# First image's sums joined by a matmul, first strip in two pieces of rows, output projection for four tiles at once

**Profile.** One profiled execution on the slowest core, in us unless ns is written; L12 is line 12 of the kernel. 1 busy time (PEld: TensorE's weight loads), 2 busy tenths in 40 slices (PEclk: granted clock), 3 DMA queues, 4 the chain that ended last, 5 costly groups with the idle time before them and its releaser, 6 DMA issues.

```text
span 860.3 us, 32550 instructions
## 1 busy us (share of the span) xinstructions
PE 818.8 (95%) x12850; PEld 665.4 (77%) x12850; DVE 616.5 (72%) x1198; ACT 579.9 (67%) x1154; POOL 264.7 (31%) x335
## 2 busy tenths in 40 slices
PE   1379999999999999999999999999999999999997
PEld 0258888888788888888888888878888888888886
DVE  6657877788787876778777776777766777667543
ACT  3246677666767777776776777677777767777664
POOL 1223224343334322243223422222222222232221
PEclk9969999999999999999999999999999999999999
DMA  7695446554445655544565555556565555655521
GB/s 268 139 252 153 116 114 144 126 131 114 114 116 115 145 123 126 118 117 105 116 139 134 126 132 144 135 129 154 136 153 148 132 129 133 160 133 147 134 77 51
DMA packets 65505, 115.66 MB, mean 134 GB/s; under 512 B 15874, under 2 KB 17066, under 8 KB 64970
## 3 DMA queue, kind: packets, MB, share of 16 engines
q1 hardware_dynamic: 62470, 109.71, 51.9%
q0 software_dynamic: 1904, 2.31, 1.1%
q10 hardware_dynamic: 980, 1.55, 0.7%
HBM read 11.01 MB, written 8.59 MB: 23 GB/s over the span
## 4 chain that ended last, share of the span: by engine, by line
PE 93%; DMA 3%; DVE 1%; ACT 1%; issue 1%; SPq 1%; POOL 0%; ACTq 0%; DVEq 0%; POOLq 0%
PE ps_s L340 34%; PE ps_ft L375 14%; PE ps_o L383 8%; PE ps_g L346 6%; PE ps_u L346 5%; PE ps_s L414 4%; PE ps_z L406 4%; PE ps_s L417 4%; PE ps_s L415 4%; PE ps_z L409 4%; PE ps_z L407 4%; DMA sums<-st 1%; DMA stack<-parts 1%; DMA id<-in_eye 1%; SPq L249 1%
## 5 line engine op out<-in xcount | busy, mean ns | idle before, releaser
L340 PE MATMUL ps_s<-cw,stack 128*128 128x85 f16 (+1 forms) x7168 | 458.8, 203 | 3.7 <-DVE f L764 3.7
L340 PEld LDWEIGHTS ps_s<-cw,stack 128*128 128x128 f16 (+1 forms) x7168 | 381.5, 99 | 53.2 <-DVE f L764 4.1
L570 POOL TENSOR_TENSOR yl<-y,yh 128x340 f16<-128x340 f32 x256 | 224.7, 878 | 561.2 <-ACT yh L509 561.2
L509 ACT ACTIVATE yh<-y 128x340 f16<-128x340 f32 x256 | 124.7, 487 | 206.0 <-DVE y L796 121.5
L790 DVE SCALAR_TENSOR_TENSOR ul<-ps_u,uh 128x340 f16<-128x340 f32 x256 | 130.0, 508 | 116.6 <-ACT uh L500 116.6
L721 DVE TENSOR_TENSOR parts<-xn,parts 128x1024 f16<-128x1024 f32 x96 | 117.5, 1226 | 90.0 <-ACT parts L472 90.0
L375 PE MATMUL ps_ft<-id,f 128*85 128x128 f32 x1024 | 163.1, 282 | 0.2 <-ACT ft L494 0.2
L494 ACT ACTIVATE ft<-ps_ft 85x512 f32<-85x512 f32 x256 | 149.7, 585 | 17.2 <-PE ps_ft L375 14.8
L764 DVE TENSOR_TENSOR f<-ps_s,g 128x340 f32<-128x340 f32 x256 | 129.1, 504 | 15.5 <-PE ps_s L417 5.4
L504 ACT ACTIVATE g<-ps_g,gsc 128x340 f32<-128x340 f32 x256 | 137.7, 538 | 0.8 <-PE ps_g L346 0.5
L500 ACT ACTIVATE uh<-ps_u 128x340 f16<-128x340 f32 x256 | 115.2, 450 | 22.8 <-PE ps_u L346 22.7
(11 more groups left out here) (77 smaller groups left out, 632.8 us busy)
## 6 DMA issues: line engine op xcount, KB each, us to landing
stack<-parts SPq DMA_DIRECT2D x502, 130.0 KB, 2.6
stack<-parts SPq DMA_DIRECT2D x128, 65.0 KB, 2.0
out_y<-yo SPq DMA_DIRECT2D x16, 512.0 KB, 2.9
stack<-parts SPq DMA_DIRECT2D x124, 64.5 KB, 2.0
stack<-parts SPq DMA_DIRECT2D x124, 64.0 KB, 2.0
x<-in_x SPq DMA_DIRECT2D x3, 2048.0 KB, 10.1
x<-in_x SPq DMA_DIRECT2D x4, 512.0 KB, 6.9
gathered<-sums POOLq DMA_DIRECT2D x32, 24.0 KB, 2.7
```

The costliest lines, as they stand in the source:

```text
L340: mm(ps_s[i % 2][:, HID * q:HID * (q + 1)], pixels(kind, i, q, dy, rows), w[0:rows, m, :], start=(q == 0 and m == 0), stop=False)
L509: nc.scalar.activation(yh[:, i % 2, :], y32[:, i % 2, :], ACT.Copy).then_inc(s_yh, 1)
L570: nc.gpsimd.tensor_tensor(yl[:, k, :], y32[:, k, :], yh[:, k, :], ALU.subtract).then_inc(s_yl, 1)
```

**Starting point.**

- time, median of 3 runs (lowest to highest): 861.08 us (860.65 to 861.73)
- the profiled execution: its own time, its span: 862.21 us, 860.3 us
- busy: PE, PEld, DVE, ACT, POOL: 95%, 77%, 72%, 67%, 31%
- the chain that ended last: PE 93%, DMA 3%, DVE 1%, ACT 1%, issue 1%
- PE busy, 100 to 800 us: 100.0 us of each 100
- DVE busy, 100 to 300 us; 500 to 800 us: 80 us; 70 us of each 100
- mean granted TensorE clock, 41.5 to 68 us; 68 to 800 us: 0.68; 1.00 of full speed
- TensorE's first projection (L346): 41.57 us
- second layer's weight scales on DVE, L601 to L646: 17.24 to 21.66 us
- f16 product of 340 columns on PE (L407), 100 to 800 us: 0.14 us in the chain
- last addition to the output's buffer (L774): ends at 857.3 us

**Computes.**

```python
def layer(x, W_in, W_dw, fft_weight, W_out):        # x: 4 x 32 x 128 x 128, f32
    v = group_norm(x)                               # 32 groups of one channel: mean and variance of each channel of an image
    xm = einsum('bchw,oc->bohw', v, W_in)           # 32 -> 3 * 85 channels
    x_spatial, x_freq, x_gate = split(xm, 3, axis=1)
    out_spatial = depthwise_conv_3x3(x_spatial, W_dw)
    out_freq = irfft2(rfft2(patches_8x8(x_freq)) * fft_weight)
    fused = gelu(x_gate) * (out_spatial + out_freq)
    return x + einsum('bchw,oc->bohw', fused, W_out) # 85 -> 32 channels
# two layers, one after the other, with their own weights
```

**Modification.**

- The first image's sums: VectorE writes each partition's 48 sums into one of four column groups (zeros in the others), and one f32 matmul with a 128 x 128 matrix of 16 identities of 32 x 32 brings the four bands' sums to every partition, in PSUM. The other images keep the way over DRAM; of these, the second image's sums are now taken in steps 0 to 7 and sent in step 8, and reading follows sending by one step instead of two.
- The first strip is normalized, split and loaded as rows 0 to 71 and rows 72 to 127, by two queues instead of three. Tiles 0 to 3 wait for the first piece, tiles 4 to 7 for the second.
- The first layer's eight tap copies move from ScalarE to VectorE. VectorE's preparation of the weights moves in among and behind the splits, and fewer filler matmuls run (24 instead of 40), after the low parts of the first piece.
- Image 2 and the other edges are loaded after strip 1, and image 3 after strip 4, instead of after strips 0 and 1.
- The output projection and the addition are done for four tiles at once (512 columns, every fourth step) instead of for two (256 columns, every second step); the last group is still done in step 258.

The diff, cut; `norm_piece`, `lo_piece` and `hi_piece` do for the rows of a piece what `norm`, `lo_part` and `hi_part` do for a strip:

```diff
-WARM = 40
+WARM = 24
+
+OUT = 4
 KH = P * (P // 2 + 1)
...
-FIRST_LOADS = [(PAIRS_HI[i::3], PAIRS_LO[i::3], THIRDS[i::3]) for i in range(3)]
-
-
-STATS = [(0, 0), (0, 1), (0, 2), (1, 0), (0, 3), (1, 1), (1, 2), (1, 3)]
-
-GATHER = {2: 23, 3: 36, 4: 55, 5: 68, 6: 100, 7: 132}
-GATHER[1] = 0
-READ, AGGREGATE = 2, 5
-
-
-def build(nc, x_in, edges_in, w_raw, w_fft, w_out, basis, inverse, eye32, fold, sums, y_out):
+PIECES = ((0, 72), (72, H))
+FIRST_LOADS = [(PAIRS_HI[i::2], PAIRS_LO[i::2], THIRDS[i::2]) for i in range(2)]
+
+
+STATS = [(0, 0), (0, 1), (1, 0), (0, 2), (1, 1), (0, 3), (1, 2), (1, 3)]
+
+GATHER = {1: 8, 2: 36, 3: 40, 4: 68, 5: 72, 6: 100, 7: 132}
+READ, AGGREGATE = 1, 4
+
+SUMMING = {1: range(8), 2: (21, 23, 25, 29, 31, 33, 37, 39), 3: (53, 55, 57, 61, 63, 65, 69, 71)}
...
-        edge = [sb(f"edge{i}", [128, B, 2, H]) for i in range(LAYERS)]
+        edge1 = sb("edge1", [128, B, 2, H])
         out_edge = sb("out_edge", [128, 2, H])
...
+        edge = [yo[0][:, :].rearrange("p (b s h) -> p b s h", b=B, s=2), edge1]
...
+        squares_sb = sb("squares_sb", [128, 2, 128])
+
+        id32, same = squares_sb[:, 0, :], squares_sb[:, 1, :]
+        own = sb("own", [128, Q])
+        apart = sb("apart", [128, Q, 2 * STRIPS * 6])
...
+        def load_piece(eng, piece, by):
+
+            (hi, lo, thirds), loaded = FIRST_LOADS[by], s_first[piece][by]
+            first, last = PIECES[piece]
+            a, z = (TW * (1 + first) if first else 0), (TW * (1 + last) if last < H else SC)
+            before = len(ORDER) * piece
+            for k in (0, 1, 3):
+                _, (_, dx, _) = GROUPS[k]
+                eng.wait_ge(s_xh, before + ORDER.index(dx) + 1)
                 for load in hi:
                     if load[0] == k:
-                        load_pair(eng, strip, load, loaded[0])
-            eng.wait_ge(s_xl, 3 * strip + ORDER.index(1) + 1)
+                        load_pair(eng, 0, load, loaded[0], a, z)
+            eng.wait_ge(s_xl, before + ORDER.index(1) + 1)
             for load in lo:
-                load_pair(eng, strip, load, loaded[0])
-            eng.wait_ge(s_xl, 3 * strip + ORDER.index(-1) + 1)
+                load_pair(eng, 0, load, loaded[0], a, z)
+            eng.wait_ge(s_xl, before + ORDER.index(-1) + 1)
             for load in thirds:
-                load_third(eng, strip, load, loaded[1])
+                load_third(eng, 0, load, loaded[1], a - 2 * TW if a else 0, z - 2 * TW if z < SC else SC)
...
-            load_strip(sp, 0, FIRST_LOADS[0], s_stk[0])
-            sp.dma_start(edge[0][:, 1:B, :, :], edges_in[:, 1:B, :, :]).then_inc(s_edge_in[1], 16)
-            load_image(2)
+            for piece in range(len(PIECES)):
+                load_piece(sp, piece, 0)
             for strip in range(1, ALL):
-                load_strip(sp, strip, (PAIRS_HI, PAIRS_LO, THIRDS), s_stk[strip % 2])
+                load_strip(sp, strip)
                 if strip == 1:
+                    sp.dma_start(edge[0][:, 1:B, :, :], edges_in[:, 1:B, :, :]).then_inc(s_edge_in[1], 16)
+                    load_image(2)
+                if strip == 4:
                     load_image(3)
...
+            weights(0)
+            pe.wait_ge(s_apart, 1)
+            mm(ps_o[:, 0:Q * 2 * STRIPS * 6], same, apart[:, :, :].rearrange("p q n -> p (q n)"),
+               start=True, stop=True).then_inc(s_joined, 1)
+            spread_out(0)
+            weights(1)
+            spread_out(1)
...
+                strip = tile // TPS
                 if strip == 0:
-                    for k in (1, 2):
-                        pe.wait_ge(s_first[k - 1][kind], count(FIRST_LOADS[k]))
+                    for by in range(2):
+                        pe.wait_ge(s_first[tile // (TPS // 2)][by][kind], count(FIRST_LOADS[by]))
+                else:
+                    pe.wait_ge(s_stk[strip % 2][kind], (strip + 1) // 2 * count((PAIRS_HI, PAIRS_LO, THIRDS)))
+
+            def begins(tile):
...
-                if live(i, -4) and i % 2 == 0:
-                    k = (i - 4) % 4
-                    need(pe, s_ft, i - 2)
-                    need(pe, s_res, (i - 4) // 2)
+                if live(i, -6) and i % OUT == 2:
+                    tile = i - 6
+                    k = tile % (2 * OUT)
+                    need(pe, s_ft, tile + OUT)
+                    need(pe, s_res, tile // OUT)
                     for q in range(Q):
-                        o = mm(ps_o[C * q:C * q + C, 0:256], wo[layer(i - 4)][:, :], ft[:, k:k + 2, q, :],
+                        o = mm(ps_o[C * q:C * q + C, :], wo[layer(tile)][:, :], ft[:, k:k + OUT, q, :],
                                start=True, stop=True)
                     o.then_inc(s_o, 1)
...
+            def hi_piece(piece):
+                act.wait_ge(s_xn, 2 * piece + 2)
+                for dx in ORDER:
+                    hi(0, dx, slice(*PIECES[piece]))
 
             act.wait_ge(s_table, 1)
             nc.scalar.activation(table[:, :], table[:, :], ACT.Gelu)
             act.wait_ge(s_zero, 4 + LAYERS)
+            hi_piece(0)
             hi_of_projection(0)
             hi_of_taps(0)
-            for n in range(PLACED):
+            hi_piece(1)
+            for n in (*range(PROJECTIONS), *range(PLACED - 3, PLACED)):
                 placing(0, n)
-            for dx in ORDER:
-                hi_part(0, dx)
-            load_strip(act, 0, FIRST_LOADS[1], s_first[0])
...
-            send(0)
-            gather(0)
             root(0)
-            load_strip(pool, 0, FIRST_LOADS[2], s_first[1])
+            for piece in range(len(PIECES)):
+                load_piece(pool, piece, 1)
...
+            def first_taps():
+
+                dve.wait_ge(s_vl, 1)
+                for kind in (A, BB):
+                    for k in range(4):
+                        _, dx, part = GROUPS[k][kind]
+                        v.tensor_copy(cw[0][C * k:C * k + C, 3 * kind:3 * kind + 3, :],
+                                      (vh, vl)[part][C * k:C * k + C, dx + 1::3, :]).then_inc(s_taps, 1)
...
+            def part_bands():
+
+                v.tensor_tensor(apart[:, :, :],
+                                st[0][:, :, :].rearrange("p a b -> p (a b)")[:, None, :].broadcast_to([128, Q, 2 * STRIPS * 6]),
+                                own[:, :, None].broadcast_to([128, Q, 2 * STRIPS * 6]), ALU.mult).then_inc(s_apart, 1)
 
...
+                if e == 0:
+                    dve.wait_ge(s_joined, 1)
+                    v.bn_aggr(mv[:, 0, :], ps_o[:, 0:Q * 2 * STRIPS * 6]).then_inc(s_mv, 1)
+                else:
+                    dve.wait_ge(s_gathered, 16 * Q * e)
+                    v.bn_aggr(mv[:, e, :], gathered[:, :, :].rearrange("p a b -> p (a b)")).then_inc(s_mv, 1)
...
+            for n in range(4):
+                image_stats(0, n)
             maxima(0)
-            for n, between in enumerate((None, None, lambda: turned(0), None, lambda: scales(0), lambda: scale(0),
-                                         None, None)):
-                if between:
-                    between()
+            for n in range(4, 2 * STRIPS):
                 image_stats(0, n)
+            part_bands()
+            turned(0)
+            aggregate(0)
+            variance(0)
+            scales(0)
+            refine(0)
+            refine_more(0)
+            inverse_root(0)
+            edge_root(0)
+            norm_piece(0)
+            scale(0)
             merge(0)
-            spectrum(0)
+            lo_piece(0)
+            norm_piece(1)
             lo_of_projection(0)
             lo_of_taps(0)
+            lo_piece(1)
+            first_taps()
+            spectrum(0)
             maxima(1)
             turned(1)
             scales(1)
             spectrum(1)
-            for piece in NORMALIZING:
-                piece(0)
-            norm(0)
-            for dx in ORDER:
-                lo_part(0, dx)
-            for n in range(2 * STRIPS):
-                image_stats(1, n)
...
-                if live(i, -5) and i % 2 == 1:
-                    tile = i - 5
+                if live(i, -7) and i % OUT == 3:
+                    tile = i - 7
                     l, b, k = place(tile // TPS)
                     row = TH * (tile % TPS)
-                    need(dve, s_o, tile // 2 + 1)
+                    need(dve, s_o, tile // OUT + 1)
                     if l == LAYERS - 1 and tile % TPS == 0:
                         need(dve, s_out[k % 2], 16 * ((tile // TPS - B * STRIPS) // 2))
-                    xv = x[:, b, row:row + 2 * TH, TW * k:TW * k + TW]
-                    staging = yo[k % 2][:, TW * row:TW * (row + 2 * TH)].rearrange("p (r w) -> p r w", w=TW)
+                    xv = x[:, b, row:row + OUT * TH, TW * k:TW * k + TW]
+                    staging = yo[k % 2][:, TW * row:TW * (row + OUT * TH)].rearrange("p (r w) -> p r w", w=TW)
                     v.scalar_tensor_tensor(xv if l + 1 < LAYERS else staging,
```

(127 more changed lines are left out.)

78 lines of the change are left out of this document (47 added, 31 removed).

**Estimate beforehand.** TensorE was taken to bound the tiles, after a starting chain and one GpSimd wait. 861.1 - 9.5 - 8 - 16 + 0.7 = 828 us, plus 1.5 allowance: 829.8 us, range 821 to 841.

**Effect.** The kernel now needs 2.7% less time.

| | before | after |
|---|---|---|
| time, median (lowest to highest) | 861.0 us (860.65 to 861.73) | 837.46 us (836.89 to 839.09) |
| ratio, 95% interval | | 0.9729 (0.9712 to 0.9745) |
| the profiled execution: its time, its span | 862.21 us, 860.3 us | 836.89 us, 835.1 us |

The account below looks back on a forecast made before the run.

Parts of the forecast that it names:

- all three terms: Gains forecast: 9.5 us for the projection's earlier start, 8 us for the second image's sums, 16 us for the wider projection.
- The price of the f32 product: Output projection: 0.67 us for two tiles, 0.43 us of it two passes at about two cycles per column, 0.25 us fixed.
- Counting that gain in full for all 64 groups of four tiles (16 us): Stream: half the projection's fixed parts go, 64 times 0.25, 16 us, counted in full.
- way to a slower kernel: 512-column group breaks two-deep buffers' rhythm: 0.7 us wait in each of 64 groups, gains lost, about 865 us; slower 0.03.
- The joined sums: Start: multiplication, small matmul and PSUM read, some 1 us, replace the wait from 14.85 to 22.36 us, saving about 6.5 us.
- The projection's start near 32 us: Start: the projection waits for VectorE's tap copies and second-layer scales, starting near 32 instead of 41.6 us, gaining 9.5 us.
- the two pieces: Start: with 72 of 128 rows first, splits and transfers ahead of tile 0 shrink by up to 44%, 5 us.
- The first tiles at 1.2 GHz: Ramp: TensorE will still run its first tiles at 1.2 GHz; no separate size given.
- The send in the middle of the ramp: Ramp: the second image's 6.75 us transfer drops out of the chain, with some 1 us around it: 8 us.
- The end of the kernel: End: the larger last group adds 0.4 us on TensorE and 0.3 us on VectorE, plus 0.7 us.
- 1.5 us of allowance: Whole kernel: 1.5 us added to the 828 us sum for shorter slack and starts, giving 829.8 us.

**Why the prediction was right, and where its terms were off.**

The time fell from 861.0 to 837.46 us, inside the range given, because three things happened that the prediction had named, each smaller than forecast. The main cause is the output projection for four tiles at once: put into the kernel before by itself it took 1.2% off (ratio 0.9876, 0.9855 to 0.9897, 10.7 us). The later sums of images 1 to 3 by themselves took 5.7 us off (0.9933, 0.9913 to 0.9953), and the new start about 6 us, the difference between the changed kernel with the narrow projection (11.8 us off) and those 5.7. That is 22.5 of 23.5 us; each part is known to about 2 us either way, which is enough for the rest. A gain of 31.3 us was forecast and 23.5 came: all three terms were too large, none made up for another, and the time lies in the range because the range reached 11 us to the slower side.

- **The price of the f32 product: right.** The step said that a projection of two tiles costs 0.67 us, of which 0.43 us is streaming at two cycles per column in two passes, and that the rest is fixed, so four tiles should save 0.25 us. The step with the wide projection took 1.10 us more than one without, against 2 x 0.67 before, and four tiles took 12.26 instead of 12.51 us. One such instruction grew from 391 to 604 ns with its columns from 256 to 512: 213 ns for 256 columns at 2.4 GHz are two cycles each.
- **Counting that gain in full for all 64 groups of four tiles (16 us): wrong.** In the second layer, and in the late part of the first, it came in full: 7.7 us in the 128 tiles from 120 to 248, where 0.25 us for each group make 8.0. In tiles 8 to 120 it should have been 7.0 us and was 3.1. VectorE's addition of 512 columns (0.74 us) and a strip's two sums (1.29 us) then stood in one step of 2.79 us, which made ScalarE's copies late and TensorE wait for them. At one such place the transposes came 3.35 us after those before them instead of 2.79. With the sums put into two steps 2.4 us of the 4.1 that these 28 groups had lost came back, and the kernel took 834.67 us; the rest stands mostly in four groups, whose cause is open. VectorE's mean share (79% in that stretch) did not show this; a sum over one step would have. The prediction had the mechanism, waits in the two-deep buffers, only as its way to a slower kernel.
- **The joined sums: right.** A multiplication, a matmul and a read from PSUM replaced the way over DRAM, and the aggregation moved from 22.36 to 14.22 us. From the last of the sums to the aggregation it is 1.5 us instead of 7.8, so 6.3 us saved where 6.5 were forecast; the other 1.8 us came because VectorE finished the sums at 12.74 instead of 14.55 us.
- **The projection's start near 32 us: wrong by 3.5 us.** VectorE was done with the second layer's scales at 32.07 us, as forecast. But TensorE's fillers now stood behind that layer's small matmuls in its stream; they ran from 30.69 to 35.56 us, and the projection began when they ended. The Trainium skill (TensorE: Matmul & The Clock Gate, The mechanism) has matmuls start and end in program order; this case's trace agrees, the projection's part of the chain starting at 35.56 us right where the fillers' part ends. In the run without fillers the projection waited for those scales and not for a transfer, so how much the two pieces shortened the transfers (5 us in the forecast) stays open. The prediction moved VectorE's work and the transfers and left TensorE's own order out.
- **What that cost in the end: nothing that shows.** Without the fillers the projection began 3.15 us earlier, at 32.41 us, of which only 1.7 us reached tile 0, since ScalarE first split a part of a coming strip. Tile 7 was still 1.7 us ahead, tile 16 no longer, and the kernel took 836.67 us (ratios 0.9728 and 0.9729). In that run's trace the second image's sums were sent 1.5 us before the load of image 2 had landed, and the send took 7.06 us instead of 3.4; TensorE idled 1.4 us behind that, and the group of tiles 8 to 11 took 1.9 us longer. The fillers' delay is thus not the missing time.
- **The first tiles at 1.2 GHz: half right.** The granted clock was at half from about 38.5 to 41.9 us and products of 340 columns started 0.28 us apart at 39.1 us; at 36.3 us they had started 0.16 us apart, and from 42.6 us on it was 0.15 and 0.14. So tile 0 had slow passes, but everything from 42 us on ran at 2.4 GHz, where the kernel before was at half clock from 42.3 to 52.5 and again from 59.4 to 66.2 us. By the Trainium skill (TensorE: Matmul & The Clock Gate, Back-to-back issue gap) isolated products of N columns start N / 1.2 GHz apart, or N / 2.4 GHz plus 2.5 ns, 0.283 and 0.144 us for 340; this case's trace agrees with both.
- **The send in the middle of the ramp: right in kind, 8 us forecast, 5.7 measured.** Its transfer stood with 6.75 us in the chain, but TensorE had work in its buffers for the first part of it and idled 3.73 us; the half clock that followed (to 66.2 us) fits the rest. The length of a transfer in the chain was taken for the time it cost. The prediction also named the wait as one of GpSimd's stream; it was VectorE that stood 5.45 us before overwriting the sums' buffer, and TensorE behind it. With the sums, their send and the load of image 2 moved later, TensorE was busy through that stretch at full clock.
- **The end of the kernel: right.** The last group's matmuls took 1.11 instead of 0.68 us, the last addition 0.75 instead of 0.48, together the 0.7 us that were forecast.
- **The price of the way to a slower kernel: its terms do not give it.** It was put at about 865 us. A wait of 0.7 us in each of 64 groups is 44.8 us, and on the forecast of 829.8 us that alone makes 874.6, before any gain is taken as lost. In the changed kernel the longest of the 28 groups from tile 8 to 120 was 0.9 us over 12.26 us, and all together were 4.1 us over.

Forecast against measured, in terms: 9.5 against about 6 for the start, 8 against 5.7 for the send, 15.3 (with the end) against 10.7 to 11.7 for the projection, and 1.5 us of allowance in the other direction.

**What to carry to other kernels.**

A larger group saves its fixed cost on the engine that is full, and makes the burst behind it larger on the others: add up each engine's work in the single step that gets the burst, and move whatever else stands in that step. Before a chain is shortened, write down the order of each engine's own stream too, fillers included, since an instruction that costs nothing in idle time delays the work behind it once that is ready (here the projection by 3.15 us, though not the end). And a gain ahead of a ramp can be lost again behind it, where transfers meet that did not meet before: here 1.7 us at tile 7 were gone by tile 16.

**What the runs showed of the hardware.**

- Where the fillers stood changed when the clock was at half, and not the end of the kernel (one profiled execution each). With 24 of them at 21.7 to 25.8 us, TensorE was at 1.2 GHz from about 27.8 to 44.8 us; with none, the products were 0.28 us apart until 40 us and 0.14 us apart from 41 us on, so the full clock came sooner than with the earlier fillers. With them directly ahead of the ramp the clock fell at about 38.5 us and was back at about 41.9 us.
- The same ramp can run differently. In the kernel before the granted clock was at half from 42.3 to 52.5 us and tile 0's transposes came at 54.26 us; with only the projection made wider, which changes no instruction ahead of those transposes, it was at half from 41.5 to 48.3 us and they came at 52.61 us.
- The granted clock in the record was 1.00 from 37 to 40 us in the run without fillers, although its products, 0.28 us apart, ran at 1.2 GHz there. It showed full speed from the start of the run through the whole ramp, so a 1.00 at the start of a record is not by itself a sign of 2.4 GHz. The Trainium skill (TensorE: Matmul & The Clock Gate, Seeing it yourself) warns that clock events on this chip have been seen to be unreliable and should be checked against another measure; this case's trace agrees, by the spacing of equal products.
- The same 24 KB send took 6.75 us beside the transfers of a strip's stacks in the kernel before (DMA share 1.09 while it ran) and 7.06 us in the run without fillers (share 1.04), against 3.4 us in the changed kernel (share 0.87) and 2.78 us for the first image's send, during which the share fell from 0.99 to 0.01.
